# One row-tiled, one column-tiled and one full run for every two blocks of an attention stream

### What is the reference?

```python
def _L0_attn_ref(x, Wq, bq, Wk, bk, Wv, bv, Wo, bo):
    q, k, v = x @ Wq + bq, x @ Wk + bk, x @ Wv + bv      # x (2, 4096, 2048)
    def to_heads(t):                                     # 32 heads of 64 columns
        return t.reshape(B, S, d, h).transpose(0, 2, 1, 3)
    ...
    scores = jnp.einsum('bdsh,bdth->bdst', q, k) / SCALE # SCALE = sqrt(32)
    weights = jax.nn.softmax(scores, axis=-1)
    feats = jnp.einsum('bdst,bdth->bdsh', weights, v)
    ...
    return feats @ Wo + bo
...
x = x + _L0_attn_ref(_layernorm(x, axis=-1), ...)
x = x + _L0_ffn_ref(_layernorm(x, axis=-1), ...)         # gate, up, SiLU, down; 5632 hidden
```

### Which lines change?

In every pair of heads, the even block now has scores, the weighted values of the two blocks before and, in three of the blocks, a round of norms; the odd block has scores and then the whole production of two blocks (18 matmuls). The norms of a pair are taken in three rounds of four column-tiled matmuls (queries, and two rounds of keys) in place of 12 full matmuls; the maxima of the rounds are spread by a masked multiplication and one 24-column matmul with ones in place of a 2-column swap. The denominators' and the weighted values' rows stand in another order, so that the two halves of a denominator are added in two operations in place of four, and a head's features are multiplied in one operation in place of two; the scratch tensor of the features is laid out for it and read back in eight loads in place of two. The first output projections, taken in the last pair, begin earlier, and some loads there are in another order. `scores` and the exponentials are as before.

```diff
-FIRST, PER = matmuls(STREAM[:11]) - LATE, matmuls(later(2))
-SLACK = (0, NP - 1)
+FIRST, PER = 16 * 11 - LATE, 16 * 18
...
 def target(b):
-    if b % 2 == 1 or b // 32 in SLACK:
-        return paced(b)
-    return paced(b - 1) + (paced(b + 1) - paced(b - 1)) * 3 // 8
+    return paced(b) if b % 2 == 1 else paced(b - 1) if b >= 1 else 0
...
+RND = ["QAB", "ABQ"] + ["QAB"] * (NP - 2)
+ROUND_AT = {4: (1, "A"), 10: (1, "B"), 20: (1, "Q")}
+T_AT = {23: 1}
+for _p in range(2, NP):
+    ROUND_AT.update({32 * (_p - 1) + _x: (_p, _r) for _x, _r in ((14, "Q"), (24, "A"), (26, "B"))})
+    T_AT[32 * (_p - 1) + 29] = _p
...
 def aside(b):
-    return (60 * max(0, b - 32 * (NP - 1) - 17) + 13) // 14
+    return 6 * max(0, (b - 32 * (NP - 1) - 11) // 2)
...
             elif w == "n":
-                e.reduce_max(out=kqm[:, i:i + 1], in_=ps, axis=AX.X).then_inc(v_ev, 1)
...
+                e.reduce_max(out=kqm[:, c:c + 1], in_=ps, axis=AX.X).then_inc(v_ev, 1)
+                e.wait_ge(v_ev, EV0[n + 1])
+                e.tensor_scalar(out=spr[:, :, c, :], in0=mask2, scalar1=kqm[:, c:c + 1], scalar2=None,
+                                op0=ALU.mult).then_inc(v_sp, 1)
...
 def copy_out(d):
-            for r in range(0, 128, 32):
-                s = r ^ 32
-                e.tensor_tensor(out=rcp[r:r + 32, :], in0=bkf(5)[s:s + 32, :], in1=dns[r:r + 32, :],
+            for r in (0, 64):
+                e.tensor_tensor(out=rcp[r:r + 64, :], in0=bkf(5)[64 - r:128 - r, :], in1=rcp[r:r + 64, :],
                                 op=ALU.add).then_inc(v_sm, 1)
...
-        def norm(p, i):
-            e.matmul(ps, onesd[:, :], sq[x % 2][:, :], start=True, stop=True).then_inc(p_mm, 1)
+        def norm(p, kind):
...
+            e.wait_ge(g_sq, 4 * (3 * p + n + 1))
...
+            for c in range(4):
+                t = e.matmul(ps[32 * c:32 * c + 32, :], halves[:, :], sq[c][:, :], start=True, stop=True)
+            t.then_inc(p_mm, 1)
...
         for b in range(NB):
             scores(b)
-            if b // 32 in SLACK:
-                ready = b % 16 != 1
+            if b % 2 == 0:
+                while through < b:
+                    weighted(through)
+                    through += 1
+                if b in ROUND_AT:
+                    norm(*ROUND_AT[b])
             else:
-                ready = b % 2 == 0
-            while through < b and ready:
-                weighted(through)
-                through += 1
-            go(part, target(b) - (target(b - 1) if b >= 1 else 0))
-            go(first, aside(b) - (aside(b - 1) if b >= 1 else 0))
+                if b in T_AT:
+                    spread_maxima(T_AT[b])
+                go(part, target(b) - target(b - 1))
+                go(first, aside(b) - aside(b - 1))
+        weighted(NB - 2)
         weighted(NB - 1)
```

More of the change, by code:

```diff
@@ L34, in later @@
 def later(p):
[L35 to L43, removed]
+    return [(p, "q", 0, ()), (p, "q", 1, ())] + [(p, "k", i, ()) for i in range(8)] + \
+           [(p, "v", i, ()) for i in (0, 4, 1, 5, 2, 3, 6, 7)]
 PARTS = [
@@ L47 @@
     [(0, "q", 1, ()), (0, "k", 1, ()), (0, "v", 1, ()), (1, "k", 0, ())],
[2 rows of a table removed]
[2 rows of a table added]
     [(0, "k", 4, ()), (0, "v", 4, ()), (1, "k", 3, ())],
[3 rows of a table removed]
-]
[L55 to L58, removed]
[3 rows of a table added]
+]
+STREAM = [(1, "k", 7, ()), (1, "q", 0, ()), (1, "q", 1, ())]
+STREAM += [(1, "v", i, ()) for i in (0, 4, 1, 5, 2, 3, 6, 7)]
 STREAM += [g for p in range(2, NP) for g in later(p)]
@@ L61 @@
 VORD = [[i for (p, w, i, _) in MAIN if (p, w) == (x, "v")] for x in range(NP)]
-NORM = [[s for part in PARTS for (_, _, _, sides) in part for (_, s) in sides if s != "t"]]
-NORM += [[s for (p, _, _, sides) in STREAM for (_, s) in sides if s != "t" and p == x] for x in range(1, NP)]
+RND = ["QAB", "ABQ"] + ["QAB"] * (NP - 2)
[4 more added lines that the diff above has]
+    T_AT[32 * (_p - 1) + 29] = _p
+SQUARES = {13: (0, (0, 2)), 14: (0, (1, 3)), 24: (1, (0, 2)), 28: (1, (1, 3))}
 EVAC = {"q": 4, "k": 2, "v": 1, "n": 1, "t": 1}
 HEADN = sum(len(part) for part in PARTS)
[L68 to L94, removed]
-FIRST, PER = matmuls(STREAM[:11]) - LATE, matmuls(later(2))
-SLACK = (0, NP - 1)
+FIRST, PER = 16 * 11 - LATE, 16 * 18
 def paced(b):
@@ L112, in target, with rounds, quota, ended @@
 def target(b):
-    if b % 2 == 1 or b // 32 in SLACK:
-        return paced(b)
-    return paced(b - 1) + (paced(b + 1) - paced(b - 1)) * 3 // 8
+    return paced(b) if b % 2 == 1 else paced(b - 1) if b >= 1 else 0
+def rounds(order):
+    return sum(len(sides) for (_, _, _, sides) in order)
+def quota(tt):
+    if tt < 4:
+        return 0
+    g = tt // 4 - 1
+    count = [16 * len(o) + rounds(o) for o in PARTS]
+    return sum(count[:g]) + (count[g] * (tt % 4 + 1) + 3) // 4
+GR, BANK, PREV, last = [], [], [], {4: None, 5: None, 6: None, 7: None}
+ENDS0, ENDS = [[] for _ in range(33)], [[] for _ in range(NB)]
+def ended(group, bank, slot):
+    PREV.append(last[bank])
+    last[bank] = len(GR)
+    GR.append(group)
+    BANK.append(bank)
+    slot.append(group)
+_done = _tt = 0
+for _m, (_p, _w, _i, _sides) in enumerate([g for o in PARTS for g in o]):
+    for _step in range(16):
+        for _r in [_r for (_s, _r) in _sides if _s == _step] + [None]:
+            _done += 1
+            while _tt < 32 and quota(_tt) < _done:
+                _tt += 1
+            if _r is not None:
+                ended((_p, "t", 0) if _r == "t" else (_p, "n", _r), 4 + (_m + 2) % 4, ENDS0[_tt])
+    ended((_p, _w, _i), 4 + _m % 4, ENDS0[_tt])
+HEADG = len(GR)
+_done = 0
+for _b in range(NB):
+    _other = 7 - (HEADN + _done // 16) % 2
+    if _b in ROUND_AT:
+        ended((ROUND_AT[_b][0], "n", ROUND_AT[_b][1]), _other, ENDS[_b])
+    if _b in T_AT:
+        ended((T_AT[_b], "t", 0), _other, ENDS[_b])
+    while _done < target(_b):
+        _done += 1
+        if _done % 16 == 0:
+            _n = _done // 16 - 1
+            ended(STREAM[_n][:3], 6 + (HEADN + _n) % 2, ENDS[_b])
+GIX = {g: n for n, g in enumerate(GR)}
+NG = len(GR)
+ON_ACT = [n < HEADG and (p, w) in ((0, "k"), (0, "v"), (1, "k")) for n, (p, w, _) in enumerate(GR)]
+EV0, EA0 = [0], [0]
+for (_, _w, _), _a in zip(GR, ON_ACT):
+    EV0.append(EV0[-1] + (0 if _a else EVAC[_w]))
+    EA0.append(EA0[-1] + (EVAC[_w] if _a else 0))
+LASTG = [GIX[(p, w, i)] for p in range(NP) for (w, i) in (("q", 1), ("k", 7), ("v", 7))]
+FN = list(range(NH - 1)) + [NH + 2, NH + 6]
 AHEAD = ((1, 0), (1, 1), (0, 0), (0, 1))
@@ L217, in build @@
     bvs = alloc("bvs", [128, 16], F32)
-    kqm = alloc("kqm", [128, 12], F32)
+    kqm = alloc("kqm", [128, 3], F32)
+    mask = alloc("mask", [128, 8], F32)
+    spread = alloc("spread", [128, 24], F32)
     kmx = alloc("kmx", [128, 2], F32)
@@ L355, in build @@
     d_v = [sem("d_v0"), sem("d_v1")]
-    v_mx, v_pr, a_nl, a_nr, a_bb = (sem(n) for n in ("v_mx", "v_pr", "a_nl", "a_nr", "a_bb"))
+    v_sp, v_mx, a_nl, a_nr, a_bb = (sem(n) for n in ("v_sp", "v_mx", "a_nl", "a_nr", "a_bb"))
     p_qk, a_ex, p_av, v_av, v_sm, v_rc, v_fn, d_ft = (
@@ L399, in spill @@
         def spill(p, h):
[L400 to L404, removed]
+            e.wait_ge(v_fn, FN[2 * p + h + 1])
+            e.dma_start(out=featd[h, :, p], in_=fst[h][:, :]).then_inc(d_f[h], 16)
         def load_wo(f):
@@ L422, in load_features @@
         def load_features(a0, a1):
-            e.dma_start(out=fts3[:, a0:a1, :],
-                        in_=featd.ap().rearrange("a p t -> p a t")[:, a0:a1, :]).then_inc(d_ft, 16)
+            for h in range(2):
+                for f in range(2):
+                    r = 64 * h + 32 * f
+                    e.dma_start(out=fts3[r:r + 32, a0:a1, :].rearrange("r a (q t) -> r a q t", q=2),
+                                in_=featd[h, f, a0:a1].rearrange(
+                                    "a (q r) t -> r a q t", q=2)).then_inc(d_ft, 16)
         w = NP - 1
@@ L433, in sync @@
         turn_values(w, late[0])
-        load_wo(1)
+        spill(w - 1, 1)
         turn_values(w, late[1])
-        spill(w - 1, 1)
-        turn_values(w, late[2])
         e.wait_ge(p_mm, GIX[(w, "v", 3)] + 1)
         for h in range(2):
-            e.wait_ge(d_f[h], 32 * w)
-        load_features(0, 4)
+            e.wait_ge(d_f[h], 16 * w)
+        load_features(0, 8)
+        turn_values(w, late[2])
+        load_features(8, w)
         turn_values(w, late[3])
-        load_features(4, w)
+        load_wo(1)
         load_res(1)
@@ L454, in sync @@
             load_res(i)
-        e.wait_ge(v_fn, 2 * NH)
+        e.wait_ge(v_fn, FN[NH])
         load_res(7)
@@ L495, in load_weight, with square @@
             e.dma_start(out=weight(p, w)[:, :], in_=WT[w][p]).then_inc(wload(p, w)[0], 16)
[L497 to L501, removed]
-            else:
[L503 to L506, removed]
+        def square(p, n, c):
+            kind, h = RND[p][n], c // 2
+            if kind == "Q":
```

(161 more changed lines are left out.)

39 lines of the change are left out of this document (16 added, 23 removed), and 10 rows, old and new, of the table PARTS.

### What does the profiler show before the change?

How to read it: one execution, slowest core, us unless ns; L and a number is a source line. 1 busy time by engine, 2 the same in 40 slices (tenths; PEclk the granted TensorE clock), 3 DMA queues, 4 the chain that set the end, 5 groups by cost and what they waited for, 6 DMA issues and landing times.

```text
span 2911.0 us, 49031 instructions; the slowest of 8 cores (2903.6 to 2911.0 us)
## 1 busy us (share of the span) xinstructions
PE 2826.0 (97%) x18402; PEld 1132.3 (39%) x18402; DVE 1228.4 (42%) x1524; ACT 1469.2 (50%) x1354; POOL 283.3 (10%) x381
## 2 busy tenths in 40 slices
PE   5989999999999999999999999899999999999999
PEld 3523333333333333333333333244444444444443
DVE  7833453453453443544544544363232322223233
ACT  5977666666666666666666666633313031221301
POOL 3320111111201201101101101000000000000000
PEclk9999999999999999999999999999999999999999
DMA  9802121222222222111111112715626163553614
GB/s 277 234 12 41 32 41 33 36 36 39 36 36 41 35 35 41 21 28 27 26 30 23 30 30 73 232 44 188 217 69 232 46 231 116 173 174 102 239 50 174
DMA packets 146563, 260.67 MB, mean 90 GB/s; under 512 B 74706, under 2 KB 78624, under 8 KB 133792
## 3 DMA queue, kind: packets, MB, share of 16 engines
q1 hardware_dynamic: 136672, 221.81, 24.3%
q0 software_dynamic: 9664, 35.73, 7.6%
HBM read 261.95 MB, written 20.71 MB: 97 GB/s over the span
## 4 chain that ended last, share of the span: by engine, by line
PE 88%; DVE 4%; issue 4%; ACT 2%; DMA 2%; POOL 0%; DVEq 0%; ACTq 0%; SPq 0%; POOLq 0%
PE PSA L1002 31%; PE PSA L1171 10%; PE PSA L1220 10%; PE PSA L1178 10%; PE PSA L1053 9%; PE PSA L1078 8%; PE PSA L1084 3%; PE PSA L1121 3%; PE PSA L975 2%; DMA xst<-xb 1%; DVE rcp L691 1%; ACT pt L897 1%; DVE rcp L699 1%; ACT lnst L870 1%; DVE stat L647 0%
## 5 line engine op out<-in xcount | busy, mean ns | idle before, releaser
L897 ACT ACTIVATE pt<-PSA,biasB 128x1024 bf16<-128x1024 f32 x1024 | 1084.8, 1113 | 618.8 <-PE PSA L1053 617.1
L1002 PE MATMUL PSA<-lnxT,wb 128*128 128x512 bf16 x4352 | 1058.9, 380 | 6.1 <-DVE kqm L623 2.8
L1002 PEld LDWEIGHTS PSA<-lnxT,wb 128*128 128x128 bf16 x4352 | 387.5, 98 | 606.0 <-issue 220.8
L1053 PE MATMUL PSA<-qq,kk 64*128 64x512 bf16 x2048 | 317.1, 383 | 11.4 <-ACT pt L897 10.7
L1078 PE MATMUL PSA<-pt,vv 128*32 128x512 bf16 x4096 | 313.6, 383 | 5.7 <-DMA vv<-vts 3.6
L1171 PE MATMUL PSA<-ln2xT,wgb 128*128 128x512 bf16 x1408 | 311.2, 379 | 2.4 <-ACT ln2xT L918 1.2
L1178 PE MATMUL PSA<-ln2xT,wub 128*128 128x512 bf16 x1408 | 311.2, 379 | 0.0
L956 ACT ACTIVATE gsil<-PSA,sgc 128x1024 bf16<-128x1024 f32 x44 | 49.1, 1116 | 488.8 <-PE PSA L1171 488.8
L623 DVE TENSOR_REDUCE kqm<-PSA 128x1 f32<-128x512 f32 x192 | 132.3, 689 | 274.4 <-PE PSA L975 273.9
L806 DVE SCALAR_TENSOR_TENSOR gub<-PSA,suc,gsil 128x1024 bf16<-128x1024 f32 x44 | 56.5, 1284 | 447.6 <-PE PSA L1178 447.6
L611 DVE TENSOR_SCALAR kk<-PSA,bks 64x512 bf16<-64x512 f32 x226 | 169.4, 750 | 125.8 <-PE PSA L1002 121.3
(11 more groups left out here) (107 smaller groups left out, 1722.3 us busy)
## 6 DMA issues: line engine op xcount, KB each, us to landing
wdi<-wd SPq DMA_DIRECT2D x44, 1024.0 KB, 5.9
xst<-xb SPq DMA_DIRECT2D x32, 1024.0 KB, 11.8
wb<-wq POOLq DMA_DIRECT2D x16, 512.0 KB, 5.3
wob<-wo POOLq DMA_DIRECT2D x16, 512.0 KB, 5.8
owbf<-wob SPq DMA_DIRECT2D x4, 2048.0 KB, 16.5
out<-res SPq DMA_DIRECT2D x8, 1024.0 KB, 3.9
wb<-wk POOLq DMA_DIRECT2D x15, 512.0 KB, 5.9
wb<-wv POOLq DMA_DIRECT2D x15, 512.0 KB, 5.2
```

The source lines that it names most:

```text
L897: e.activation(out=pt[b % 4][:, qh * TO:(qh + 1) * TO], in_=bkf(2 * qh, 2), func=AF.Exp, bias=biasB[w % 2][:, x // 16:x // 16 + 1], scale= ...
L1002: m = e.matmul(ps.rearrange("p (i t) -> p i t", t=128), wt[:, fi * 128:(fi + 1) * 128], lnx4[:, i, :, fi, :], start=(fi == 0), stop=(fi == ...
L1053: t = e.matmul(bkf(2 * qh + th), kk[w % 2][r:r + 64, c:c + 128], qq[w % 2][h][r:r + 64, qh * 512:(qh + 1) * 512], start=True, stop=True)
```

### What were the times without the change?

| | before |
|---|---|
| median of 3 timed runs | 3211.58 us (2912.99 to 3415.14) |
| profiled execution, its own time | 2912.64 us |
| span of the profile (slowest core) | 2911.0 us |
| spans of the 8 cores | 2903.6 to 2911.0 us, granted clock 0.998 to 0.999 |
| TensorE busy with matmuls | 2826.0 us, 97% |
| ScalarE busy | 1469.2 us, 50% |
| VectorE busy | 1228.4 us, 42% |
| share of TensorE in the chain that ended last | 88% |

### Faster or slower?

Slower: a run takes 1.9% more time than it did.

| | before | after |
|---|---|---|
| undisturbed executions | 2912.99 and 2913.00 us | 2965.93 to 2967.81 us |
| profiled execution, its own time | 2912.64 us | 2965.93 us |
| span of the profile | 2911.0 us | 2964.4 us |
| TensorE busy | 2826.0 us, 97% | 2791.2 us, 94% |
| VectorE busy | 1228.4 us, 42% | 1067.9 us, 36% |

The ratio after to before is 1.0186, 95% interval [1.0156, 1.0215]: the change made the kernel slower by about 54 us, where 28 us were forecast. Whether that is more than 2% the interval leaves open. The medians over all executions (3015.14 after, 3062.29 before) stand the other way round only because executions with one die at a lower granted clock fell into both; the ratio leaves them out.

A forecast was written before the change was run, and what follows sets the result against it. TensorE was taken to bound the blocks. From 2912 us, about 70 of savings came off, 103 of new wait came on and 5 more came off: 2940 us, range 2890 to 2975.

The forecast's parts named there:

- The wait: Odd block's scores, middle pairs: the second half waits for the exponentials; TensorE idles about 0.5 us per couple, 112 in all.
- The savings: Middle pairs: fewer runs, fewer norm matmuls and less idle time ahead of norms save about 70 us together.
- runs that go: Middle pairs: four runs per two blocks in place of five, over 224 couples, save about 27 us.
- norm matmuls that go: Middle pairs: nine of 12 norm matmuls go, at 0.217 us each over 14 pairs, saving 27 us.
- waits ahead of norms: Middle pairs: most of TensorE's idle time ahead of the norms goes, some 16 of 17.9 us.
- A change of tiling: TensorE: each run of matmuls in one tiling costs about 0.10 to 0.12 us on top of its matmuls.
- The outer pairs: First and last pair of heads: they come out even, with fewer runs but the same wait.
- the head part: The kernel's head part: it gains some 3 us.
- The feared waits of the early projections: Output projections begun earlier: they may wait for their loads for a few us.
- The strongest way to end faster: Exponentials free the banks early enough, the wait nearly vanishes, near 2830 us; faster by over 2% had chance 0.10.

### Why the prediction had the right direction and half the size

**The main cause.** The kernel became slower by about 54 us (ratio 1.0186 [1.0156, 1.0215]) because the odd block's scores now follow the even block's too soon: the 1.40 us of production that stood between them went behind the odd block's scores. (An even block and the odd one behind it are a couple, and a stretch of TensorE's matmuls in one tiling is a run: a couple had five runs and now has four.) The second half of the odd block's scores may be written only when the even block's second exponential has read its banks. With 3/8 of the production put back between the two blocks, and all else of the change kept, the kernel took 2863.1 us in place of 2963.2. With the four runs kept and the exponentials cut to half their columns it took 2830.2 us. (The kernels of this comparison copy the values unturned, which left the changed kernel's middle pairs at 1604.7 us, against 1604.6 with the turning.) In both of these runs the two halves of the odd block's scores start 0.226 us apart, in the changed kernel 0.864 us (medians). Both came out below the old kernel's 2912 us, so nothing else in the change costs what the wait costs.

**The wait, right in kind and sized too small.** The prediction said that the next scores' second half starts some 2.7 us after the first scores, that 2.22 us of work lie before it, and that TensorE idles about 0.5 us per couple, 112 us in all, less 9 us filled by the rounds of norms. Measured in the trace after, the second half starts 2.81 us after the even block's first scores, because 0.14 us pass from the end of the second exponential to the matmul. The work in between lasts only 2.17 us: in the run with cut exponentials, where nothing waits, that is the distance. So a couple without norms loses 0.638 us, and over all couples of the middle pairs, those with rounds of norms among them, the mean is 0.592 us, 0.592 x 224 = 133 us, where 112 - 9 = 103 were put. (The rounds fill 0.046 x 224 = 10 us, as forecast.) These 30 us are the miss of the whole forecast (2940 against about 2966 us) and a little more, which larger savings gave back. The step that failed is this term of the sum. Of its 2.7 us, 0.48 to 0.55 were the way from the scores to the first exponential (0.55 measured) and 2.12 the two exponentials, which with 0.55 leaves 0.03 us for the release of the banks in place of 0.14; and the work in between was put 0.05 us too long.

**How the idle column reads.** The rows show the wait as 0.47 us of idle time per couple, because a matmul is drawn 0.39 us long while two starts in a stream lie 0.22 us apart. The loss is read from starts: 0.864 - 0.226 = 0.638 us. Over the middle pairs the idle column ahead of the scores adds up to 97.0 us, where starts give 133:

```profile
L1051 PE MATMUL PSA<-qq,kk 64*128 64x512 bf16 x1792 | 310.7, 382 | 97.0 <-ACT pt L895 95.5
```

The Trainium skill, "Perfetto Trace Analysis", section "Identifying the Most-Contended Engine", says that the share of time that TensorE is busy with matmuls is no good measure of how close a kernel is to the limit, since matmuls are pipelined. This trace agrees: in the middle pairs after the change TensorE reads 1506.4 us busy of 1604.6, 94%, while by the starts it waited for 133 us, 8%.

**The savings, near in sum.** The prediction put 27 us on runs that go, 27 us on norm matmuls that go and 16 us on waits ahead of norms, about 70 us. With the wait removed by the shorter exponentials the middle pairs took 1471.3 us against 1546.4 in the old kernel: 75 us. Of these, 224 x 0.106 = 24 us are the runs (a couple without norms took 6.582 us with five runs and 6.476 with four). The other 51 us are the norms, for which 27 + 16 = 43 were put: against 224 couples without norms and with 18 production matmuls (of 6.582 us in the old kernel too, of 6.476 with the shorter exponentials) the norms and the spreading of their maxima made the middle pairs 72 us longer in the old kernel and 21 us in the changed one. The 16 us of waits came from the idle column, which reads too short here as well: by distances of starts the norms and the production between them come some 34 us late in the old kernel's middle pairs and 4 in the changed one's. Against this a round of norms cost 0.32 us (6.796 - 6.476) where 0.217 was put. That the 70 us came near 75 is in part luck. A change of tiling thus has a price that the prediction read well (0.10 to 0.12 us) from runs of six and nine matmuls that took 1.40 and 2.05 us. The Trainium skill, "TensorEngine Tiling (Array Packing)", section "Key Properties", says that changing the tiling mode drains TensorE. These runs agree, with 0.106 us for a run more.

**The outer pairs, nearly right.** They were said to come out even. The first pair took 80.1 us in place of 84.1, the last 85.3 in place of 85.4, and the head part ended 1.8 us earlier where 3 us were forecast (stretches cut at starts of scores). The feared waits of the early projections do not show in the sum.

**The other side.** The strongest way to end faster was said to be that the wait nearly vanishes and the kernel ends near 2830 us. That is the time of the kernel with cut exponentials (2830.2 us): the savings were all there, and the wait alone turned them into a loss.

**Parts do not add.** The new order of runs alone, in the old kernel with its old norms, made the kernel take 3047.7 us; it cost 7.513 - 6.903 = 0.61 us per couple. On the new norms the same order cost 7.164 - 6.708 = 0.456. The new norms with the old order gained 6.903 - 6.708 = 0.195 us, 44 us in all. So a part measured on one order of runs does not tell its worth on the other. One contribution is visible in the timeline of the changed kernel: a round of norms (L974) stands ahead of the second half of the scores, where TensorE has to wait anyway, and the idle time there falls to 0.26 us.

```profile
1212.66 0.39 PE L974 MATMUL PSA<-sq,halves 128*32 128x512 bf16 x4
1212.98 0.39 PE L1051 MATMUL PSA<-qq,kk 64*128 64x512 bf16 x2
1213.63 0.39 PE L1051 MATMUL PSA<-qq,kk 64*128 64x512 bf16 x2 [0.26 <-ACT pt L895]
```

The other is that the old norms, gathered in one run, wait for VectorE: in the old kernel with the new order the 84 couples with norms were 43 us longer in sum than as many couples without.

### What carries over to other kernels?

Before work is gathered into longer runs to save changes of tiling, write down for each shared buffer the loop that frees it (here: scores, two exponentials, next scores, 2.81 us with the 0.14 us of release in it) and check that the work left between its two ends is at least as long. A run more at 0.106 us was cheaper than the 0.638 us that it covered; three matmuls of 0.217 us each, put between the two scores, would by these numbers be about enough (an estimate; it was not tried). Read waits from the distances of starts, with the release latency in them, and not from ends that are drawn too long.

### What did the runs show of the hardware that was not expected?

From the end of an exponential to the first matmul that may overwrite its bank 0.14 us passed (1206.37 to 1206.50, and the same in the next couple). Two exponentials over 1024 columns took 2.12 us and two over 512 columns 1.27 us, so half the columns saved 40% and not half. Norms that follow each other at short distance in one long run of production cost far more than their matmuls: in the old kernel with the new order of runs couples with two norms among 19 matmuls took 7.84 us and up to 8.68, where one without took 7.34 us with as many matmuls. In one of them, of 8.31 us, VectorE began the maximum of the first norm only when two reciprocals, 3.37 us together, were done, and the second norm waited for it.
